# Second-layer attention: query subtractions moved from VectorE to GpSimd, diagonal blocks of the placed probabilities moved from GpSimd copies to DMA

### Which function is being tuned?

```
x = x + L0_attn(layernorm(x))        # causal, 16 heads of 8, rotary
x = x + spectral_ffn(layernorm(x))
x = x + L1_attn(layernorm(x))        # the change is here
x = x + moe(layernorm(x))            # 64 experts, top 6, and a shared one

def L1_attn(h):                      # h: (2, 1024, 128)
    q = h @ Wq;  k, v = split(h @ Wkv, 2)
    q, k, v = heads(q), heads(k), heads(v)           # (2*16, 1024, 64)
    probs = softmax(q @ k.T * 64**-0.5, axis=2)
    return unheads(probs @ v) @ Wo + bo
```

### What was edited?

`KEYS = 2`: pieces 0 and 1 (keys) keep their low part on VectorE. For pieces 2 and 3 (queries) ScalarE, after the high part, also copies the whole bank (128x512, scaled) into a new tile `copy` in SBUF, and GpSimd subtracts the high part from this copy in two halves; `side` is then free after ScalarE's copy. There is one `copy` tile, so ScalarE waits for the previous subtraction before it writes it. The semaphore `qk_taken` is split into `k_taken` and `q_taken`. In exchange the four blocks with a = c are no longer copied by GpSimd: all 16 blocks of a quad go by DMA, 8 issued by SyncE (a = 0, 1) and 8 by GpSimd (a = 2, 3). On GpSimd a subtraction stands one unit after its piece, ahead of the quad that ends there.

```diff
--- before.py
+++ after.py
@@ -678,13 +678,10 @@
     BLOCKS = UNITS // PER_BLOCK
     END = UNITS + 2 * PER_BLOCK
     SLOTS, PROBS, TURNED, RING = 3, 2, 2, 3
-    PIECES, QK = 6, 4
+    PIECES, QK, KEYS = 6, 4, 2
     PIECE_AT = [2, 4, 6, 11, 9, 15]
     VALUES_AT = [[], [], [], [], [0, 1, 2], [3, 4, 5], [6, 7], [], [], [], [], [], [0, 1, 2], [3, 4, 5], [6, 7], []]
     LOAD_AT, SPLIT_AT = 7, 8
-
-    AWAY = [(a, c) for a in range(4) for c in range(4) if a != c]
-    BY_SYNC = 8
 
     def unit(self, u):
 
@@ -725,6 +722,20 @@
         if u % self.PER_STEP == 13 and n - 1 < self.BLOCKS or n == self.BLOCKS and i == 5:
             return n - 1
         return None
+
+    def low_on_pool(self, n):
+
+        return self.KEYS <= n < self.QK
+
+    def copies(self, s, n):
+
+        on_pool = [i for i in range(self.QK) if self.low_on_pool(i)]
+        return len(on_pool) * s + on_pool.index(n) + 1
+
+    def copied_before(self, s, n):
+
+        on_pool = [i for i in range(self.QK) if self.low_on_pool(i)]
+        return (s, n - 1) if n > on_pool[0] else (s - 1, on_pool[-1])
 
     def weights_at(self, u, place):
 
@@ -756,14 +767,15 @@
         neg_max, sums = sb("neg_max", [P, plan.PER_STEP]), sb("sums", [P, 2, plan.PER_BLOCK])
         inv, inv_wide = sb("inv", [P, plan.PER_BLOCK]), sb("inv_wide", [P, TPB, L1_PER, L1_HD])
         inv_sb, attnT = sb("inv_sb", [P, HALF]), sb("attnT", [P, HALF])
+        copy = sb("copy", [P, HALF])
 
         w_in = [T["l1_w_ready"], sem("w_in")]
         w_hi_ready, w_lo_ready = sem("w_hi_ready"), sem("w_lo_ready")
-        qk_products, qk_hi, qk_taken = sem("qk_products"), sem("qk_hi"), sem("qk_taken")
+        qk_products, qk_hi, copied = sem("qk_products"), sem("qk_hi"), sem("copied")
+        k_taken, q_taken = sem("k_taken"), sem("q_taken")
         v_products, v_taken, keys_in = sem("v_products"), sem("v_taken"), sem("keys_in")
         scores_ready, max_ready, probs_ready = sem("scores_ready"), sem("max_ready"), sem("probs_ready")
         turned_ready, quad_in = sem("turned_ready"), [sem(f"quad_in{i}") for i in range(plan.RING)]
-        band_kept = sem("band_kept")
         quad_in_pool = [sem(f"quad_in_pool{i}") for i in range(plan.RING)]
         values_done, inv_ready, wide_ready = sem("values_done"), sem("inv_ready"), sem("wide_ready")
         spread_ready, spread_taken, attn_ready = sem("spread_ready"), sem("spread_taken"), sem("attn_ready")
@@ -780,6 +792,10 @@
 
         def in_place(m, a, c):
             return probsT[BANDS[c], m % plan.RING, a].rearrange("p k i -> p (k i)")
+
+        def taken(s, n):
+
+            return (k_taken, plan.KEYS * s + n + 1) if n < plan.KEYS else (q_taken, QB * s + n - plan.KEYS + 1)
 
         def by_tile(tokens):
 
@@ -798,7 +814,7 @@
 
             def copy_keys(s, half):
                 columns = slice(half * HALF, (half + 1) * HALF)
-                sp.wait_ge(qk_taken, plan.QK * s + half + 1)
+                sp.wait_ge(k_taken, plan.KEYS * s + half + 1)
                 for h, rows in enumerate(HALVES):
                     for part in (k_hi, k_lo):
                         sp.dma_start(part[HALVES[1 - h], s % BATCH, h, columns].bitcast(F32),
@@ -808,8 +824,9 @@
                 sp.wait_ge(turned_ready, QUAD * (m + 1))
                 if m >= plan.RING:
                     sp.wait_ge(values_done, (m - plan.RING) // L1_PER + 1)
-                for a, c in plan.AWAY[:plan.BY_SYNC]:
-                    sp.dma_start(in_place(m, a, c), as_turned(m, a, c)).then_inc(quad_in[m % plan.RING], 16)
+                for a in range(2):
+                    for c in range(4):
+                        sp.dma_start(in_place(m, a, c), as_turned(m, a, c)).then_inc(quad_in[m % plan.RING], 16)
 
             for half in range(QB):
                 copy_keys(0, half)
@@ -848,10 +865,10 @@
             def score(u):
                 s, qb, h, t = plan.unit(u)
                 if u % plan.PER_STEP == 0:
-                    pe.wait_ge(qk_taken, plan.QK * s + 3)
+                    pe.wait_ge(q_taken, QB * s + 1)
                     pe.wait_ge(keys_in, COPIES * (s + 1))
                 if u % plan.PER_STEP == plan.PER_BLOCK:
-                    pe.wait_ge(qk_taken, plan.QK * (s + 1))
+                    pe.wait_ge(q_taken, QB * (s + 1))
                 wait(pe, probs_ready, u - plan.SLOTS + 1)
                 rows = q[:, s % BATCH, h, (qb * TPB + t) * P:(qb * TPB + t + 1) * P]
                 for c in range(0, SEQ, HALF):
@@ -865,8 +882,7 @@
                 if k == 0:
                     for m in (L1_PER * n, L1_PER * n + 1):
                         pe.wait_ge(quad_in[m % plan.RING], 128 * (m // plan.RING + 1))
-                        pe.wait_ge(quad_in_pool[m % plan.RING], 64 * (m // plan.RING + 1))
-                        pe.wait_ge(band_kept, 4 * (m + 1))
+                        pe.wait_ge(quad_in_pool[m % plan.RING], 128 * (m // plan.RING + 1))
                     pe.wait_ge(v_taken, (plan.PIECES - plan.QK) * (s + 1))
                     wait(pe, attn_ready, n)
                 for h, rows in enumerate(HALVES):
@@ -875,7 +891,7 @@
                 if k == KT - 1:
                     last.then_inc(values_done, 1)
 
-            side_reader = [qk_taken, 0]
+            side_reader = [q_taken, 0]
 
             def side_free(reader, count):
                 wait(pe, *side_reader)
@@ -899,7 +915,8 @@
 
             for n in range(plan.PIECES):
                 project(0, n, first_bank(n))
-            pe.wait_ge(qk_taken, plan.QK)
+            pe.wait_ge(k_taken, plan.KEYS)
+            pe.wait_ge(q_taken, QB)
             pe.wait_ge(v_taken, plan.PIECES - plan.QK)
             pe.wait_ge(*T["consts_loaded"])
             score(0)
@@ -916,8 +933,10 @@
                     mix(n)
                 if u < U and (made := plan.piece_at(u)) is not None:
                     s, p = made
-                    if p < plan.QK:
-                        side_free(qk_taken, plan.QK * s + p + 1)
+                    if plan.low_on_pool(p):
+                        side_free(copied, plan.copies(s, p))
+                    elif p < plan.QK:
+                        side_free(*taken(s, p))
                     else:
                         side_free(v_taken, (plan.PIECES - plan.QK) * s + p - plan.QK + 1)
                     project(s, p, side[:])
@@ -937,8 +956,7 @@
                 if t == 0 and m >= plan.TURNED:
                     before = m - plan.TURNED
                     dve.wait_ge(quad_in[before % plan.RING], 128 * (before // plan.RING + 1))
-                    dve.wait_ge(quad_in_pool[before % plan.RING], 64 * (before // plan.RING + 1))
-                    dve.wait_ge(band_kept, 4 * (before + 1))
+                    dve.wait_ge(quad_in_pool[before % plan.RING], 128 * (before // plan.RING + 1))
                 nc.vector.transpose(turned[:, m % plan.TURNED, :, :, t, :],
                                     probs[:, u % plan.PROBS, :].rearrange("p (k c i) -> p c k i", c=4, i=32)).then_inc(turned_ready, 1)
 
@@ -953,7 +971,7 @@
                     else:
                         last = nc.vector.scalar_tensor_tensor(q[HALVES[1 - h], b, h, columns], bank[rows, :], L1_SCALE,
                                                               q[rows, b, h, columns].bitcast(F32), ALU.mult, ALU.subtract)
-                last.then_inc(qk_taken, 1)
+                last.then_inc(k_taken if is_key else q_taken, 1)
 
             def invert(n):
                 dve.wait_ge(probs_ready, plan.PER_BLOCK * (n + 1))
@@ -976,7 +994,8 @@
                                         ALU.add).then_inc(mix_added, 1)
 
             for n in range(plan.QK):
-                low(0, n, first_bank(n))
+                if not plan.low_on_pool(n):
+                    low(0, n, first_bank(n))
             maximum(0)
             for u in range(plan.END):
                 n, i = divmod(u, plan.PER_BLOCK)
@@ -990,7 +1009,8 @@
                     divide(n)
                 if (n := plan.add_at(u)) is not None:
                     add_mix(n)
-                if 0 < u <= U and (made := plan.piece_at(u - 1)) is not None and made[1] < plan.QK:
+                if 0 < u <= U and (made := plan.piece_at(u - 1)) is not None and made[1] < plan.QK and (
+                        not plan.low_on_pool(made[1])):
                     low(*made, side[:])
 
         @block.scalar
@@ -1009,6 +1029,10 @@
                 for h, rows in enumerate(HALVES):
                     nc.scalar.activation((k_hi if is_key else q)[rows, s % BATCH, h, columns], bank[rows, :], ACT.Copy,
                                          scale=1.0 if is_key else L1_SCALE).then_inc(qk_hi, 1)
+                if plan.low_on_pool(n):
+                    if plan.copies(s, n) > 1:
+                        act.wait_ge(*taken(*plan.copied_before(s, n)))
+                    nc.scalar.activation(copy[:], bank, ACT.Copy, scale=1.0 if is_key else L1_SCALE).then_inc(copied, 1)
 
             def take_values(s, n, bank):
```

(23 more changed lines are left out.)

### What did one profiled run look like?

How to read it: one execution, slowest core, us unless ns; L and a number is a source line. 1 busy time by engine, 2 the same in 40 slices (tenths; PEclk the granted TensorE clock), 3 DMA queues, 4 the chain that set the end, 5 groups by cost and what they waited for, 6 DMA issues and landing times. The chain is left out here.

```text
span 1455.6 us, 20301 instructions
## 1 busy us (share of the span) xinstructions
PE 1275.5 (88%) x6408; PEld 777.8 (53%) x6408; DVE 1286.6 (88%) x2123; ACT 801.2 (55%) x1324; POOL 533.4 (37%) x669
## 2 busy tenths in 40 slices
PE   5999999986588898888988889898896579999998
PEld 3444444444445455454554545545443458888886
DVE  6878887744699999999999999999996679999998
ACT  2166666652466555665556655556553346666665
POOL 3312212212155555555555555555555001111110
PEclk9999999986689999999999999999998689999999
DMA  5711110000166656667566675666755057767662
GB/s 189 246 31 32 30 31 31 2 1 1 29 164 163 185 148 161 166 163 184 150 161 165 163 184 150 160 165 164 183 147 130 17 128 166 162 144 163 147 158 67
DMA packets 69802, 182.97 MB, mean 126 GB/s; under 512 B 17984, under 2 KB 27840, under 8 KB 65536
## 3 DMA queue, kind: packets, MB, share of 16 engines
q1 hardware_dynamic: 57264, 148.04, 40.1%
q0 software_dynamic: 12288, 33.57, 9.0%
q10 hardware_dynamic: 144, 0.07, 0.0%
HBM read 54.07 MB, written 9.96 MB: 44 GB/s over the span
## 5 line engine op out<-in xcount | busy, mean ns | idle before, releaser
L1025 ACT ACTIVATE a_probs<-a_scores,a_neg_max 128x1024 f32<-128x1024 f32 x256 | 285.5, 1115 | 263.1 <-DVE a_neg_max L931 260.6
L931 DVE TENSOR_REDUCE a_neg_max<-a_scores 128x1 f32<-128x1024 f32 x256 | 307.9, 1203 | 10.7 <-PE a_scores L860 8.0
L942 DVE STREAM_TRANSPOSE a_turned<-a_probs 128x1024 f32<-128x1024 f32 x256 | 315.1, 1231 | 2.5 <-ACT a_probs L1025 0.6
L1071 POOL COPY a_probsT<-a_turned 32x1024 f32<-32x1024 f32 x256 | 265.4, 1037 | 13.6
L873 PE MATMUL a_out_ps<-a_probsT,a_v 128*64 128x512 f32 x1024 | 244.1, 609 | 7.4 <-DMA a_probsT<-a_turned 7.4
L1069 POOL DMA_DIRECT2D a_probsT<-a_turned x256 | 124.6, 494 | 326.8 <-DVE a_turned L942 178.2
L859 PE MATMUL a_scores<-a_k_hi,a_q 128*128 128x512 f32 x512 | 222.3, 434 | 15.8 <-ACT a_probs L1025 13.0
L579 ACT ACTIVATE a_probsT<-a_slots 128x1024 f32<-128x1024 f32 (+1 forms) x192 | 153.4, 811 | 108.1 <-PE a_slots L401 106.6
L860 PE MATMUL a_scores<-a_k_lo,a_q 128*128 128x512 f32 x512 | 206.6, 404 | 0.0
L859 PEld LDWEIGHTS a_scores<-a_k_hi,a_q 128*128 128x128 f32 x512 | 99.5, 194 | 82.5 <-issue 39.1
L1360 POOL TENSOR_TENSOR moe_w_lo<-moe_w,moe_w_hi 128x384 fp32r<-128x384 f32 x33 | 43.3, 1315 | 269.1 <-ACT moe_w_hi L1326 269.1
(11 more groups left out here) (193 smaller groups left out, 2222.8 us busy)
## 6 DMA issues: line engine op xcount, KB each, us to landing
a_probsT<-a_turned SPq DMA_DIRECT2D x512, 128.0 KB, 3.6
a_probsT<-a_turned POOLq DMA_DIRECT2D x256, 128.0 KB, 3.4
moe_comb<-comb_dram SPq DMA_DIRECT2D x64, 512.0 KB, 6.4
a_k_hi<-a_k_hi SPq DMA_DIRECT2D x64, 128.0 KB, 2.7
a_k_lo<-a_k_lo SPq DMA_DIRECT2D x64, 128.0 KB, 2.6
moe_w<-moe_w_dram SPq DMA_DIRECT2D x33, 192.0 KB, 4.8
a_q<-stacks_dram SPq DMA_DIRECT2D x32, 128.0 KB, 2.7
a_k<-stacks_dram SPq DMA_DIRECT2D x8, 512.0 KB, 4.0
```

Of the source, the lines that this page charges most:

```text
L931: nc.vector.tensor_reduce(neg_max[:, i:i + 1], scores[:, u % plan.SLOTS, :], axis=AX.X, op=ALU.max, negate=True).then_inc(max_ready, 1)
L942: nc.vector.transpose(turned[:, m % plan.TURNED, :, :, t, :], probs[:, u % plan.PROBS, :].rearrange("p (k c i) -> p c k i", c=4, i=32)).th ...
L1025: nc.scalar.activation(probs[:, u % plan.PROBS, :], scores[:, u % plan.SLOTS, :], ACT.Exp, bias=neg_max[:, j:j + 1], accum_out=sums[:, n % ...
L1071: nc.gpsimd.tensor_copy(in_place(m, a, a), as_turned(m, a, a)).then_inc(band_kept, 1)
```

### What were the times without the change?

| what | value |
|---|---|
| median of 3 runs | 1457.4 us (1453.21 to 1457.98) |
| the profiled execution: its own time, and its span | 1457.4 us, 1455.6 us |
| busy: TensorE (matmul) | 1275.5 us, 88% of the span |
| busy: VectorE | 1286.6 us, 88% |
| busy: ScalarE | 801.2 us, 55% |
| busy: GpSimd | 533.4 us, 37% |
| DMA queues q1 and q0, share of 16 engines' span | 40.1% and 9.0% |
| GpSimd subtraction L1060, 128x384, mean | 998 ns |
| block of `probsT` by DMA, 128 KB, issue to landing: SyncE, GpSimd | 3.6 us, 3.4 us (medians) |

### What happened to the run time?

New time over old: 1.0356, so slower.

The changed kernel takes 1509.9 us (median of 4 runs, 1506.97 to 1510.3) against 1457.69 us before on the same chip: a ratio of 1.0356, 95% interval 1.0327 to 1.0386. It is 52 us slower. The profiled execution has a span of 1503.5 us.

The account below looks back on a forecast made before the run. The prediction took VectorE to set the pace, with TensorE close behind. From 1457 us it took 21 for query subtractions, added 5 for late-quad waits and 4 at the start: 1445 us, range 1428 to 1472.

Parts of the forecast that it names:

- VectorE sets the pace and TensorE is close behind: Second layer's attention: VectorE busy 197.7 us of 200, TensorE 179.4, so not all the time taken off VectorE comes back.
- the 44 us of query subtractions: 64 query subtractions of 689 ns leaving VectorE in the second layer's attention, 2.8 us in each of 16 steps.
- the pair near unit 8: Two query subtractions between a score tile's last product and its maximum; full gain claimed, 15 x 1.39 = 21 us.
- the pair near the end of a step: The other two query subtractions, where TensorE already sets the time; removal claimed to become idle time, roughly 0 us.
- 4 us at the start: Added cost because the first queries pass through GpSimd before the first score: 4 us.
- late quads would cost only 5 us: Quad closing unit 7: placed 10 us after the turn, about when the values want it; 5 us added for such waits.
- the quad that the forecast priced: The quad that closes unit 7: two GpSimd subtractions (2.7 us), eight issues, a 3.4 us landing; 10 us after the turn.
- bursts could crowd each other and end near 1475 us: Quads land late before VectorE's next turn or TensorE's values, 2 us a step beyond the gain; any slower outcome 0.28.
- GpSimd's subtraction ahead of its issues would make a quad late: At the quad closing unit 7, two subtractions (2.7 us) precede eight issues; counted within the 5 us for waits.

### Why was the prediction wrong?

**Main cause.** Moving the four diagonal blocks of each quad from GpSimd copies to DMA made the kernel slower: with this part alone it took 1507.2 us, ratio 1.034 (1.028 to 1.040), where the whole change took 1509.9. With the other part alone, the query subtractions on GpSimd, it took 1429.0 us, ratio 0.981 (0.977 to 0.985). The added blocks are 33.6 MB (182.97 MB of DMA before, 216.54 after). They raised the share in which the DMA engines are busy from 0.65 to 0.83, and in the burst looked at the idle time in which the engines caught up was gone. Quads then landed late: from the turn of a quad to its last block it took 11.7 us (median) where before it took 8.7, while TensorE's product with v had started 10.4 us after the turn (median, before). TensorE's waits for placed quads came to 53.6 us in 29 waits, against one of 7.4 us before: 46 us more, where 52 us were lost. This is no full account, as with the diagonal blocks moved by DMA alone the same loss comes with 19 us more of such waits; there quads are late all the same (11.8 us). The next scores stand behind that product in TensorE's queue, so VectorE's maxima came late too (66 us of waits for scores, 8 before).

**That VectorE sets the pace and TensorE is close behind** was right. With the query subtractions alone moved, VectorE is no longer quite full (busy 191.9 us of 200 against 197.7), and TensorE is at 185.7 of 200 against 179.4.

**That of the 44 us of query subtractions about half comes back** was right in the main. The forecast was 21 us from the pair near unit 8 and nothing from the pair near the end of a step, less 4 us at the start. This is 17 us net; the subtractions alone moved gave 27. The start was over-sized: from the first projection to the first transpose it is 16.2 us before and 17.1 us with the subtractions on GpSimd, so it costs 0.9 us and not 4. Where the other 7 us come from was not looked into.

**That late quads would cost only 5 us** is the step that failed. It went by GpSimd's blocks alone (two subtractions, eight issues of 0.49 us, and the landing of 3.4 us that the kernel before has: 10 us after the turn), as if they had the DMA engines to themselves. It had no term for the blocks that SyncE issues, and those are the last to land: before the change in 60 of 61 quads, 8.7 us after the turn against 6.2 for GpSimd's (medians), and after it in 51 of 61. Of TensorE's waits for quads between 430 and 1140 us, 34.9 us ended with a block of SyncE's and 8.1 with one of GpSimd's. The forecast had itself put the DMA share at 0.87, close to the 0.83 measured, but drew nothing from it but a less likely case. The measured cost of this term is 81 us: 1509.9 with the diagonal blocks by DMA against 1429.0 with them copied, the subtractions being on GpSimd in both. The landing of GpSimd's blocks rose to 4.5 us and of SyncE's from 3.6 to 4.3, SyncE's pace went from 0.70 to 0.82 us an issue, and at the quad that the forecast priced the product started 14.1 us after the turn, where 10 were forecast.

**The gain of the subtractions vanishes under it.** With diagonal blocks by DMA the kernel takes 1507.2 us with the subtractions on VectorE and 1509.9 with them on GpSimd. Once quads land late, VectorE has idle time (busy 188.3 us of 200 with its subtractions, 175.7 without), and relieving it is worth nothing. The two parts don't add up: -27 and +51 us apart, +52 together.

**That bursts could crowd each other and end near 1475 us** was named as the way to a slower kernel. The mechanism came true, and its price was much too low; it was given as the less likely case. Its sum is loose as well: 2 us in each of 16 steps beyond the gain is 32 us on top of 1457, 1489, and only on top of the forecast of 1445 does it come near 1475.

**That GpSimd's subtraction ahead of its issues would make a quad late** was not what hurt. With the subtraction in that place and 12 blocks by DMA, TensorE waits 8.9 us for placed quads in the whole kernel (7.4 before), and with 16 blocks by DMA the kernel is as slow without the subtraction (1507.2 us) as with it (1509.9).

**Bytes or issues.** With the four extra issues kept, but 16 KB in each instead of 128, one run took 1457.4 us; with no diagonal blocks placed, one run took 1434.5. So of 75 us, 52 go with the bytes. The other 23 go with the four more issues, which are all GpSimd's, and with a split of the full blocks that is 6 and 6 instead of 8 on SyncE and 4 on GpSimd; the runs don't part these two.

Who issues matters too, and this is not fully explained. With the same bytes, 12 issues on SyncE and 4 on GpSimd left the kernel at 1506.9 us (one run), and 4 on SyncE and 12 on GpSimd made it slower, 1558.7. In the first of these a block lands in 3.6 us and SyncE needs 0.70 us an issue, as before the change; 12 issues in one line at that pace and one landing make 12.0 us, an estimate, against 11.8 measured from the turn to the last block. So the 1506.9 is no second proof that the DMA engines' throughput sets the time. The Trainium skill (DMA: Bandwidth & Descriptors, section Issuing engines are not separate DMA queues) says that DMAs of all issuing engines interleave on the same 16 DMA engines, and that further issuing engines save only the time of issuing. By it the split would matter through issuing alone; the run with 12 on SyncE agrees, while the 49 us that 12 on GpSimd cost are not settled by any run here.

### What carries over to other kernels?

Before work is moved onto the DMA engines, draw their timeline at the bursts and not only the mean share: here they were idle only just ahead of the next burst, and a third more bytes per quad removed that idle time. Ask which block of a group lands last and who issues it, and price that one: here it was SyncE's, and the forecast priced GpSimd's. Copies on an engine that nobody waits for are free, here about 253 us of GpSimd copies whose removal gained nothing (one run). When a change has two parts, judge each by itself: here one gave 1.9% and the other took 3.4%.

### What did the runs show of the hardware?

These SBUF to SBUF blocks of 128 KB moved at 201 GB/s at a busy share of 0.83, from which I estimate 242 GB/s for engines busy all the time (before: 165 at 0.65, 254), and at 211 GB/s in the burst of 5.24 MB (220 with the blocks of the next quad that moved beside it). The Trainium skill (DMA: Bandwidth & Descriptors, section Specifications) gives 435 GB/s as the ceiling of the fabric. By it the burst would take 12 us, by my estimate; it took 24.9 us here, and the measurement decides.

GpSimd issues a block in 0.49 us in every kernel here (493 ns mean after, 494 before). SyncE's pace stretched from 0.70 to 0.82 us with 8 issues per quad on each engine, and stayed at 0.70 with 12 on SyncE and 4 on GpSimd, at the same DMA share of 0.83; the landings went the same way (4.3 and 4.5 us in the first case, 3.6 and 3.5 in the second, 3.6 and 3.4 before). GpSimd's subtraction of 64x512 from SBUF took 1,273 ns, against 689 ns on VectorE out of PSUM.
